# A relative-bias table read backwards in place, first scores in four PSUM banks, and a cast moved to GpSimd

## The chip, the core and the metric

The kernel runs as one program on one core of a Trainium2 chip. The metric is device time in microseconds (us) of one execution. Five engines work side by side, each through its own instructions in order, and wait for each other through semaphores: TensorE (PE, matmuls; PEld is its weight load), VectorE (DVE), ScalarE (ACT), GpSimd (POOL), and SyncE (SP), which here only issues DMA transfers. SBUF is the memory the engines work in, with 128 partitions; PSUM holds what PE writes.

## What is computed

One decoder layer over 16 sequences of 256 tokens and 256 features, float32, in three parts. Cut to what matters:

```python
# 1 attention: 16 heads of 16; the bias is added AFTER the softmax
q, k, v = x @ Wq.T, x @ Wk.T, x @ Wv.T            # per head [256, 16]; x is layer-normed first
attn = softmax(q @ k.T * 256 ** -0.5, axis=-1)
attn = attn + rel_bias_table[i - j + 255]          # by head: one value per distance i - j
x = x + layernorm(attn @ v)
# 2 mLSTM block with 4 heads of 64 over (x, ctx, ctx): gates, scan over the sequence, decay matrix
x = x + mlstm(layernorm(x), ctx, ctx)
# 3 feed-forward with ternary weights and 8-bit activations
h = silu(quant(layernorm(x)) @ tern(w_gate).T) * (quant(layernorm(x)) @ tern(w_up).T)
out = x + quant(h) @ tern(w_down).T                # quant: scale by 127 / max|row|, round, clip
```

`tern(w)` is w divided by the mean of |w|, rounded and clipped to -1, 0, 1. The bias matrix of one head is a Toeplitz matrix: row and column enter only by their difference.

## The kernel before

**Order of the work.** Each engine's program is written out by `run`. A table gives every step (`PE_SLOTS`, `ACT_SLOTS`, ... for the two batches of a pair, `PE_FFN`, ... for the feed-forward part of one batch) a number; `PAIR_AT[p]` and `FFN_AT[b]` are added, the steps are sorted by the sum, and `body` issues them in that order. The numbers only set the order; semaphores set the time. The batches go in 8 pairs. A pair's attention and mLSTM steps overlap with the next pair's projections and scores; the feed-forward steps of all 16 batches come after the last attention step, since they use its PSUM banks and its buffer `qk`.

**Projections of a batch** (`p_` steps): layer norm (`p_ln` on DVE and POOL, `p_hat` on ACT writes `xn`), transposes into `pbank` (`p_turn`), ACT copies to `xnT`, then PE makes q, k (`p_qk`, k = 0 and 1) and v (`p_v`), all three through the one bank `pbank`. Each of q and k is split into three bfloat16 parts: ACT evacuates `pbank` into the high part (L705), DVE subtracts it (L844 `rest`), ACT makes the middle part (L708), POOL the low one (L617). SP saves the parts to DRAM (`p_save`) and loads them back stacked (`p_stack`) into `qk`.

**Scores.** `s_pair` computes the scores of two heads with queries on partitions into the two banks `ps`, and DVE takes the row maxima (L847). The eight s_pair steps of a batch give the maxima, which `s_rows` turns and SP puts beside the stacked q (`s_rows` transfers). Only then `a_pair` computes the transposed scores into the two banks `pt`, and ACT takes the exponential into a ring of four `probs` buffers (L721). Values, the bias part (`a_bias`) and transposes go through the two banks `po`.

**Bias table.** SP loads all of it (3 MB, spread over partitions by distance) into a part of `x2` that is not yet in use; ACT copies it in reverse into `toep` (L701), standing in ACT's program right behind the first copy to `xnT`. PE reads `toep` as the moving operand in `a_bias`. The feed-forward weights are then loaded into the same part of `x2` (`wraw`), after that copy.

**Weights.** The dictionary `WEIGHTS` hangs the nine weight steps on to steps of batches 2 to 4: ACT sums |w| (L677), PE adds over partitions into `mbank`, DVE makes mean and scale, ACT scales (L680), DVE clips twice (L832, L834).

**Feed-forward part of a batch** (`f_` steps, two halves of 128 tokens): PE multiplies into `ps` (gate) and `pt` (up); ACT takes the silu (L778); DVE multiplies (L952), takes the row maximum (L956) and makes the scales in five small instructions (L960 to L969); ACT adds the rounding constant (L782, `f_round`), once per half; the cast to bfloat16 (`f_quant`) is done by DVE for the first half (L973) and by ACT for the second (L786). SP turns both by DMA (`f_hturn`), PE projects down into `pbank`, ACT scales (L792, `f_down`), POOL adds the residual (L643) and SP stores.

## Time and profile before

| | us |
|---|---|
| median of 3 runs | 727.7 (723.18 to 734.94) |
| the profiled execution | 719.52 |
| its span | 717.5 |
| DVE, ACT, POOL busy | 522.6, 502.1, 341.8 |
| mean granted clock of PE | 0.927 of full speed |

The span runs from the first to the last instruction of the profiled execution; some 2 us lie around it. The page gives, for each engine, the busy time and its share of the span; a busy share is a mean over stages that have different limits. Section 2 of the page cuts the span into 40 equal slices (a slice is 17.9 us); a digit is the busy share in tenths:

```profile
PE   2346888899999999999999999978897778696774
DVE  2034676677889789789878978877753787779992
ACT  1424776676776876787678678756756889968784
PEclk9586999999999999999999999999958779899897
```

PE is thin in the first four slices, nearly full until slice 29, and less full from there on, where the feed-forward part runs (from about 560 us).

### The profile page before, as it was taken

How to read it: one execution, taken by the hardware profiler on the slowest of the kernel's cores; microseconds unless marked ns; L12 is line 12 of the kernel's file. 1: busy time of each engine (PE TensorE's matmuls, PEld its weight loads, DVE VectorE, ACT ScalarE, POOL GpSimd, SP SyncE). 2: the span in 40 equal slices, each digit the busy share in tenths (PEclk: the TensorE clock that was granted, in tenths of full speed). 3: DMA queues.
4: the chain of work that ended last, by engine and by line, in shares of the span. 5: the costliest groups of instructions: out<-in, count | busy, mean ns of one | idle time of the engine just before them, and what ended most of it. 6: DMA issues, size and time to landing. Idle time of an engine off the chain costs nothing.

```text
span 717.5 us, 13932 instructions
## 1 busy us (share of the span) xinstructions
PE 601.9 (84%) x4775; PEld 405.0 (56%) x4786; DVE 522.6 (73%) x1105; ACT 502.1 (70%) x790; POOL 341.8 (48%) x494
## 2 busy tenths in 40 slices
PE   2346888899999999999999999978897778696774
PEld 1224665567766766676676667656475335353442
DVE  2034676677889789789878978877753787779992
ACT  1424776676776876787678678756756889968784
POOL 6120124625746746674583776547447341423312
PEclk9586999999999999999999999999958779899897
DMA  9378635174354536317444542732201044434463
GB/s 204 82 184 234 169 106 126 42 198 112 75 173 119 142 110 181 95 48 209 115 110 128 164 110 78 190 93 62 98 18 36 9 127 103 104 88 112 105 151 103
DMA packets 109350, 84.60 MB, mean 118 GB/s; under 512 B 50240, under 2 KB 100576, under 8 KB 109280
## 3 DMA queue, kind: packets, MB, share of 16 engines
q1 hardware_dynamic: 109280, 83.71, 45.0%
q8 instruction: 38, 0.62, 0.4%
q14 instruction: 32, 0.26, 0.1%
HBM read 53.63 MB, written 19.17 MB: 101 GB/s over the span
## 4 chain that ended last, share of the span: by engine, by line
PE 54%; DVE 18%; issue 11%; ACT 7%; DMA 5%; SPq 2%; POOL 2%; POOLq 0%; DVEq 0%; ACTq 0%
PE po L988 16%; PE pbank L988 12%; PE ps L988 8%; PE pt L988 7%; PE mbank L988 6%; DVE qmax L847 4%; DVE toep L952 3%; DMA x<-in_L_attn_rel_bias_table 2%; PE mbank L993 2%; PE po L1008 2%; ACT toep L782 2%; DVE hmax L956 2%; DVE hsq L821 1%; ACT L663 1%; PE pbank L993 1%
## 5 line engine op out<-in xcount | busy, mean ns | idle before, releaser
L847 DVE TENSOR_REDUCE qmax<-ps 128x4 f32<-128x1024 f32 x128 | 155.9, 1218 | 62.6 <-PE ps L988 61.8
L721 ACT ACTIVATE probs<-pt 128x1024 f32<-128x1024 f32 x128 | 130.5, 1019 | 70.4 <-PE pt L988 70.4
L988 PE MATMUL ps<-qk 96*128 96x256 bf16 x512 | 80.7, 281 | 25.5 <-DVE qmax L847 15.1
L617 POOL TENSOR_TENSOR parts<-rest,parts 128x512 bf16<-128x512 f32 x32 | 37.8, 1181 | 106.8 <-ACT parts L708 106.8
L988 PE MATMUL pt<-qk 99*128 99x256 bf16 x512 | 79.4, 278 | 2.5 <-DMA qk<-mT 2.0
L988 PEld LDWEIGHTS ps<-qk 96*128 96x128 bf16 x512 | 46.9, 101 | 52.3 <-DVE qmax L847 21.6
L988 PE MATMUL po<-probs,vaug 128*32 128x256 f32 x1024 | 70.0, 391 | 0.8 <-ACT probs L721 0.7
L988 PE MATMUL mbank<-mqT,cT 64*128 64x256 f32 (+1 forms) x256 | 61.6, 363 | 6.6 <-DVE cmat L907 6.5
L988 PEld LDWEIGHTS mbank<-mqT,cT 64*128 64x128 f32 x256 | 44.8, 194 | 30.7 <-DVE cmat L907 14.9
L907 DVE SCALAR_TENSOR_TENSOR cmat<-mbank,cmat 128x384 f32<-128x384 f32 x64 | 35.1, 548 | 33.5 <-ACT cmat L764 18.4
L988 PEld LDWEIGHTS pt<-qk 99*128 99x128 bf16 x512 | 44.6, 99 | 26.1 <-issue 11.5
L643 POOL TENSOR_TENSOR qk<-qk,x 128x512 f32<-128x512 f32 x16 | 20.3, 1267 | 76.0 <-ACT qk L792 76.0
L988 PE MATMUL po<-cv,cmat 128*128 128x65 f32 x384 | 50.0, 292 | 1.4 <-issue 1.4
L988 PEld LDWEIGHTS po<-cv,cmat 128*128 128x128 f32 x384 | 49.1, 209 | 3.1 <-issue 2.9
L988 PE MATMUL pt<-wtern,qk 128*128 128x512 bf16 x121 | 34.8, 407 | 16.7 <-DVE toep L952 16.2
L988 PE MATMUL pbank<-xnT,wk 128*128 128x256 f32 x128 | 32.9, 402 | 17.3 <-DVE rest L844 17.0
L952 DVE TENSOR_TENSOR toep<-qk,pt 128x1024 f32<-128x1024 f32 x32 | 39.0, 1219 | 10.2 <-issue 5.2
L988 PE MATMUL ps<-wtern,qk 128*128 128x512 bf16 x124 | 35.9, 415 | 12.5 <-ACT qk L778 12.0
L844 DVE TENSOR_TENSOR rest<-pbank,parts 128x512 f32<-128x512 f32 x32 | 21.9, 685 | 33.3 <-ACT parts L705 33.1
L639 POOL TENSOR_SCALAR_AFFINE_SELECT cmat<-cmat 128x256 f32<-128x256 f32 x64 | 28.8, 461 | 35.8 <-DVE cmat L907 35.8
L782 ACT ACTIVATE toep<-toep,plus,hscale 128x1024 f32<-128x1024 f32 x32 | 38.7, 1233 | 6.8 <-DVE hscale L969 6.8
L763 ACT ACTIVATE cmat<-gwide,gcol 128x256 f32<-128x256 f32 x64 | 32.1, 501 | 14.5 <-PE po L988 13.4
(148 smaller groups left out, 1357.9 us busy)
## 6 DMA issues: line engine op xcount, KB each, us to landing
qk_parts<-parts SPq DMA_DIRECT2D x32, 384.0 KB, 3.4
qk<-qk_parts SPq DMA_DIRECT2D x64, 192.0 KB, 4.0
qk<-qk_parts SPq DMA_DIRECT2D x64, 128.0 KB, 3.9
gwide<-gmax_rows SPq DMA_DIRECT2D x16, 512.0 KB, 4.0
xin<-in_x SPq DMA_DIRECT2D x16, 256.0 KB, 3.0
qk<-qk_parts SPq DMA_DIRECT2D x64, 64.0 KB, 3.6
xres<-in_x SPq DMA_DIRECT2D x16, 256.0 KB, 3.0
cin<-in_ctx SPq DMA_DIRECT2D x16, 256.0 KB, 3.5
```

The costliest lines, as they stand in the source:

```text
L617: pool.tensor_tensor(parts[:, k, 2, :, :], rest[:], parts[:, k, 1, :, :], ALU.subtract).then_inc(p_lo, 1)
L639: pool.affine_select(out=low, in_=low, compare_op=ALU.is_ge, fill=0.0, base=0, pattern=[[0, 2], [1, P]], channel_multiplier=-1).then_inc(m ...
L643: pool.tensor_tensor(y[b % 2], y[b % 2], x2[:, b, :, :], ALU.add).then_inc(f_y, 1)
L721: act.activation(probs[k % RING][:].rearrange("p e t s -> p (e t s)"), pt[:].rearrange("p e t s -> p (e t s)"), ACT.Exp, scale=ATT_SCALE). ...
L763: act.activation(cmat[k][:, 0:S], gwide[:, u, k, :], ACT.Exp, bias=gcol[:, 0, u, k:k + 1], scale=-1.0).then_inc(m_dec, 1)
L782: act.activation(hround[k], gu[b % 2][:, k, :], ACT.Identity, bias=plus[:], scale=hscale[b % 2][:, k:k + 1]).then_inc(f_round, 1)
L844: dve.tensor_tensor(rest[:].rearrange("p k s -> p (k s)"), pbank[:], parts[:, k, 0, :, :].rearrange("p k s -> p (k s)"), ALU.subtract).the ...
L847: dve.tensor_reduce(view(qmax, [[1, 2], [H, TT]], 2 * k), ps[:], AX.X, ALU.max).then_inc(s_max, 1)
L907: dve.scalar_tensor_tensor(out=cmat[k][:], in0=mbank[:, 0:3 * P], scalar=DH ** -0.5, in1=cmat[k][:], op0=ALU.mult, op1=ALU.mult).then_inc( ...
L952: dve.tensor_tensor(gu[b % 2][:, k, :], gs[k], pup, ALU.mult).then_inc(f_gu, 1)
L988: return pe.matmul(o, l, r, start=start, stop=stop)
L993: last = pe.transpose(bank[:, kt * S + t * P:kt * S + (t + 1) * P], src(kt, t), identf[:])
```

## The change

- **Bias table.** It is loaded straight into `toep` in two halves of 8 heads (`t_load`), and `a_bias` reads it with a step of -1. The ACT copy L701 and the semaphore `toep_done` are gone, and `x2` is not used for it.
- **Queue of SP at the start.** The first x, then Wq, Wk, Wv with a semaphore each, then the second x. The first table half stands behind all small loads and ahead of the first `p_save`, the second behind the second `p_stack` of batch 1. `p_save` is cut in two, q's parts and k's parts. PE waits for each of the three weights where it first uses it.
- **First scores.** In batch 0 the odd s_pair steps write to `pt` instead of `ps` (`scores_of`), and a step waits for the maxima up to two steps back, not one. The first `a_pair` waits for all maxima of batch 0.
- **Weights.** The nine steps get places of their own (`PE_ONCE`, `ACT_ONCE`, ...), and their loads too (`w_load`, one at a time). PE adds the sums in `pbank` ahead of `p_turn` of batch 5. The constant ones for it lie in `xq`, not in `hh`.
- **POOL.** The memset of the key rows of ones (`kones`) moves from behind the first layer norm to behind the low part of batch 0's k. The constant `minus` is gone.
- **Cast.** `f_quant` of every second half moves from ACT to POOL: `hround` minus a broadcast `plus`, 128x1024.
- **Tables.** All slot numbers are new, and `SHIFT` moves single steps in single pairs and batches.

```diff
-WEIGHTS = {
-    ("p_hat", 2, 0): ("sum", 0), ("p_turn", 2, 0): ("sum", 1), ("p_qk", 2, 0): ("sum", 2), ("p_qk", 2, 1): ("mean", 0),
-    ("p_turn", 3, 0): ("scale", 0), ("p_qk", 3, 0): ("scale", 1), ("p_qk", 3, 1): ("scale", 2),
-    ("p_ln", 4, 0): ("round", 0), ("p_qk", 4, 0): ("round", 1), ("p_qk", 4, 1): ("round", 2),
...
+PE_ONCE = [
+    (59936, "w_mean", 0),
+]
...
+ACT_ONCE = [
+    (35153, "w_sum", 0), (46565, "w_sum", 1), (50175, "w_sum", 2), (60435, "w_scale", 0), (66871, "w_scale", 1), (68601, "w_scale", 2),
+]
...
+    (5527, "f_quant", 1), (11952, "f_out", 0),
...
+SP_ONCE = [
+    (-9404, "t_load", 0), (23326, "t_load", 1), (28987, "w_load", 0), (33226, "w_load", 1), (44495, "w_load", 2),
+]
...
+SHIFT = {
...
-def run(slots, ffn_slots, body):
-    work = [(slot + PAIR_AT[p], name, p if name in PAIR_STEPS else 2 * p + u, k) for slot, name, u, k in slots for p in range(PAIRS)]
-    work += [(slot + FFN_AT[b], name, b, k) for slot, name, k in ffn_slots for b in range(B)]
+def run(slots, ffn_slots, once, shift, body):
+    work = [(slot, name, 0, k) for slot, name, k in once]
+    work += [(slot + PAIR_AT[p] + shift.get((name, u, k, p), 0), name, p if name in PAIR_STEPS else 2 * p + u, k) for slot, name, u, k in slots for p in range(PAIRS)]
+    work += [(slot + FFN_AT[b] + shift.get((name, -1, k, b), 0), name, b, k) for slot, name, k in ffn_slots for b in range(B)]
...
+        onesf = xq[:, 0, :].bitcast(F32)
...
-        toep_rev = view(x2, [[3 * P, H], [1, 3 * P]], EARLY * TT * D)
         wraw = [view(x2, [[1, KT * F]], EARLY * TT * D + i * KT * F) for i in range(3)]
...
+        def scores_of(b, k):
+            return pt if b == 0 and k % 2 else ps
...
-            for i in range(2):
-                load_x(i)
-            for w, t in ((wq, "L0_attn_Wq"), (wk, "L0_attn_Wk"), (wv, "L0_attn_Wv")):
-                sp.dma_start(w[:], a[t].rearrange("(k p) n -> p k n", p=P)).then_inc(qkv_loaded, 16)
+            load_x(0)
+            for w, t, done in ((wq, "L0_attn_Wq", wq_loaded), (wk, "L0_attn_Wk", wk_loaded), (wv, "L0_attn_Wv", wv_loaded)):
+                sp.dma_start(w[:], a[t].rearrange("(k p) n -> p k n", p=P)).then_inc(done, 16)
+            load_x(1)
             for i, t in enumerate(("L0_xattn_ig_kernel", "L0_xattn_fg_kernel")):
                 sp.dma_start(wg[:, :, i * NH:(i + 1) * NH], a[t].rearrange("(k p) n -> p k n", p=P)).then_inc(loaded, 16)
-            tab = a["L0_attn_rel_bias_table"]
...
-                    sp.wait_ge(p_lo, due(b, 2))
+                    sp.wait_ge(p_lo, due(b, 2, k + 1))
                     for half in range(2):
                         sp.wait_ge(p_stack[half][b % 2], landed(b - 2, 6))
-                    for t in range(2):
-                        sp.dma_start(scratch[b % 2, t].rearrange("r (m p) s -> p r m s", p=P), parts[:, t, :, :, :]).then_inc(p_saved[b % 2], 16)
-                    if b == 1:
-                        sp.wait_ge(toep_done, 1)
-                        for i, n in enumerate(("L0_ffn_w_gate", "L0_ffn_w_up", "L0_ffn_w_down")):
-                            w = a[n].rearrange("(k p) n -> p k n", p=P)
-                            sp.dma_start(wraw[i].rearrange("p (k n) -> p k n", n=w.shape[2]), w).then_inc(wloaded[i], 16)
...
+                elif name == "t_load":
+                    tab = a["L0_attn_rel_bias_table"]
+                    pitch = tab.shape[1]
+                    heads = slice(k * HALF, (k + 1) * HALF)
+                    rows = bass.AP(tab.tensor, k * HALF * pitch + pitch // 2 + 1, [[1, P], [pitch, HALF], [1, 3 * P]])
+                    sp.dma_start(toep[:, heads, :], rows).then_inc(toep_loaded, 16)
+                elif name == "w_load":
+                    w = a[("L0_ffn_w_gate", "L0_ffn_w_up", "L0_ffn_w_down")[k]].rearrange("(k p) n -> p k n", p=P)
+                    sp.dma_start(wraw[k].rearrange("p (k n) -> p k n", n=w.shape[2]), w).then_inc(wloaded[k], 16)
...
-                    if b == 0:
-                        key_ones()
-                    elif b == 1:
+                    if b == 1:
...
+                    if b == 0 and k == 1:
+                        pool.wait_ge(p_lo, 2)
+                        for i in range(2):
+                            pool.memset(ks[i][STACK:MROWS, :, :], 1.0).then_inc(kones, 1)
+                        pool.wait_ge(kones, 2)
...
+                elif name == "f_quant":
+                    pool.wait_ge(f_round, due(b, TT, k + 1))
+                    pool.wait_ge(f_hqT[k][b % 2], landed(b - 2, 1))
+                    pool.tensor_tensor(hq[b % 2][k], hround[k], view(plus, [[0, F]]), ALU.subtract).then_inc(f_hq[k], 1)
...
-                        act.wait_ge(toep_loaded, 16)
-                        act.activation(toep[:], view(x2, [[3 * P, H], [-1, 3 * P]], EARLY * TT * D + 3 * P - 1), ACT.Copy).then_inc(toep_done, 1)
...
+                elif name == "w_sum":
+                    act.wait_ge(wloaded[k], 16)
+                    act.activation(wtern[:, k, :], wraw[k], ACT.Abs, accum_out=wabs[:, k:k + 1]).then_inc(wabs_done, 1)
+                elif name == "w_scale":
+                    act.wait_ge(wmean_done, 2)
+                    act.activation(wraw[k], wraw[k], ACT.Identity, bias=plus[:], scale=wscale[:, k:k + 1]).then_inc(wround, 1)
...
-                elif name == "f_quant":
-                    act.wait_ge(f_round, due(b, TT, k + 1))
-                    act.wait_ge(f_hqT[k][b % 2], landed(b - 2, 1))
-                    act.activation(hq[b % 2][k], hround[k], ACT.Identity, bias=minus[:]).then_inc(f_hq[k], 1)
...
-                    dve.tensor_reduce(view(qmax, [[1, 2], [H, TT]], 2 * k), ps[:], AX.X, ALU.max).then_inc(s_max, 1)
+                    dve.tensor_reduce(view(qmax, [[1, 2], [H, TT]], 2 * k), scores_of(b, k)[:], AX.X, ALU.max).then_inc(s_max, 1)
...
-            pe.wait_ge(qkv_loaded, 16 * 3)
...
+                    if b == MEAN_AT:
+                        pe.wait_ge(wmean_done, 1)
...
+                    pe.wait_ge((wq_loaded, wk_loaded)[k], 16)
...
-                    pe.wait_ge(s_max, due(b, HP, k))
+                    pe.wait_ge(s_max, due(b, HP, k if b else k - 1))
                     for e in range(2):
                         for t in range(TT):
-                            last = mm(ps[:, e, t, :], qs[b % 2][0:STACK, 2 * k + e, t * P:(t + 1) * P], ks[b % 2][0:STACK, 2 * k + e, :])
+                            last = mm(scores_of(b, k)[:, e, t, :], qs[b % 2][0:STACK, 2 * k + e, t * P:(t + 1) * P], ks[b % 2][0:STACK, 2 * k + e, :])
...
+                    if b == 0 and k == 0:
+                        pe.wait_ge(s_max, HP)
...
-                        pe.wait_ge(toep_done, 1)
+                        pe.wait_ge(toep_loaded, 32)
...
-                                last = mm(po[j * VW:(j + 1) * VW, 0, g * S:(g + 1) * S], both, toep[:, h, c:c + S], kt == 0, kt == TT - 1)
+                                last = mm(po[j * VW:(j + 1) * VW, 0, g * S:(g + 1) * S], both, view(toep, [[-1, S]], (h + 1) * 3 * P - 1 - c), kt == 0, kt == TT - 1)
...
+                elif name == "w_mean":
+                    pe.wait_ge(wabs_done, 3)
+                    pe.wait_ge(ones_set, 1)
+                    pe.wait_ge(p_vaug, MEAN_AT)
+                    mm(pbank[:, 0:3], onesf, wabs[:]).then_inc(wsum_done, 1)
```

**ACT at the start.** ACT's rows of before, from its first activation on (`xn` is the layer-normed x, `xnT` its transpose, `parts` the bfloat16 parts of q and k):

```order
L685 ACTIVATE xn<-xin,pshift,prstd 128x256 x2
L698 ACTIVATE xnT<-pbank 128x512
L701 ACTIVATE toep<-x 128x6144
L705 ACTIVATE parts<-pbank 128x512
L708 ACTIVATE parts<-rest 128x512
L705 ACTIVATE parts<-pbank 128x512
L708 ACTIVATE parts<-rest 128x512
```

and of the change, at the same place:

```order
L743 ACTIVATE xn<-xin,pshift,prstd 128x256 x2
L756 ACTIVATE xnT<-pbank 128x512
L760 ACTIVATE parts<-pbank 128x512
L743 ACTIVATE xn<-xin,pshift,prstd 128x256 x2
L763 ACTIVATE parts<-rest 128x512
L760 ACTIVATE parts<-pbank 128x512
L763 ACTIVATE parts<-rest 128x512
```

The table copy no longer stands between the first `xnT` and the first `parts`; batch 1's `xn` has moved up between the first high part and the first middle part.

**PE at the first scores.** PE's rows of before, from batch 1's projections on (`pbank<-xnT,wq` and `wk` are `p_qk`, `wv` is `p_v`, `ps<-qk` is an s_pair step, x20 being five of them):

```order
L988 MATMUL pbank<-xnT,wq 128x256 x4
L988 MATMUL pbank<-xnT,wk 128x256 x4
L988 MATMUL ps<-qk 128x256 x20
L988 MATMUL pbank<-wv,xnT 128x256 x4
L988 MATMUL ps<-qk 128x256 x8
L993 MATMUL pbank<-identf,xn 128x128 x4
L988 MATMUL ps<-qk 128x256 x4
L1047 MATMUL ps<-identb,mparts 48x128 x2
```

and of the change:

```order
L1045 MATMUL pbank<-xnT,wq 128x256 x4
L1045 MATMUL ps<-qk 128x256 x4
L1045 MATMUL pbank<-xnT,wk 128x256 x4
L1045 MATMUL pt<-qk 128x256 x4
L1045 MATMUL ps<-qk 128x256 x4
L1045 MATMUL pt<-qk 128x256 x4
L1045 MATMUL ps<-qk 128x256 x4
L1045 MATMUL pbank<-wv,xnT 128x256 x4
L1045 MATMUL pt<-qk 128x256 x4
L1050 MATMUL pbank<-identf,xn 128x128 x4
L1045 MATMUL ps<-qk 128x256 x4
L1045 MATMUL pt<-qk 128x256 x4
```

The eight s_pair steps of batch 0 now alternate between the two pairs of banks, and batch 1's k projection has moved behind the first of them.

**ACT late in the feed-forward part.** ACT's rows of before (`toep<-toep` is `f_round`, `qk<-toep,minus` is the cast, `qk<-pbank` is `f_down`, `qk<-ps` the silu):

```order
L782 ACTIVATE toep<-toep,plus,hscale 128x1024 x2
L786 ACTIVATE qk<-toep,minus 128x1024
L792 ACTIVATE qk<-pbank,ostep 128x256 x2
L778 ACTIVATE qk<-ps,gstep 128x1024
L782 ACTIVATE toep<-toep,plus,hscale 128x1024 x2
L778 ACTIVATE qk<-ps,gstep 128x1024
L786 ACTIVATE qk<-toep,minus 128x1024
L792 ACTIVATE qk<-pbank,ostep 128x256 x2
```

and POOL's rows of the change, at the end of its program (`qk<-toep,plus` is the cast, `qk<-qk,x` the residual sum `f_out`):

```order
L705 TENSOR_TENSOR qk<-toep,plus 128x1024
L708 TENSOR_TENSOR qk<-qk,x 128x512
L705 TENSOR_TENSOR qk<-toep,plus 128x1024
L708 TENSOR_TENSOR qk<-qk,x 128x512
L705 TENSOR_TENSOR qk<-toep,plus 128x1024 x2
L708 TENSOR_TENSOR qk<-qk,x 128x512 x3
```

The cast has left ACT, where it stood beside `f_down`, and stands on POOL between the residual sums.

## Rows read from the trace of the kernel before

**Rows 1.** The page, busy time of each engine over the span

```profile
PE 601.9 (84%) x4775; PEld 405.0 (56%) x4786; DVE 522.6 (73%) x1105; ACT 502.1 (70%) x790; POOL 341.8 (48%) x494
```

**Rows 2.** Busy time by stretch: us, PE, PEld, DVE, ACT, POOL, clock, DMA

```profile
10.00:20.00 10.00, 3.10 (x8) 2.12 (x7) 0.00 (x0) 0.00 (x0) 4.83 (x6) 0.81 1.03 230
...
60.00:80.00 20.00, 13.39 (x71) 9.80 (x70) 11.57 (x19) 11.88 (x18) 3.36 (x6) 0.82 0.63 148
...
209.00:273.00 64.00, 61.70 (x549) 44.09 (x548) 54.69 (x123) 48.13 (x87) 40.18 (x60) 1.00 0.47 127
```

**Rows 3.** Timeline of the start: start us, length us, engine, line, instruction, idle before

```profile
4.43 1.65 SPq L482 DMA_DIRECT2D x<-in_L_attn_rel_bias_table  x1
...
9.60 3.50 PE L988 MATMUL pbank<-xnT,wq 128*128 128x256 f32 x8 [0.69 <-ACT xnT L698]
...
22.12 5.32 ACT L701 ACTIVATE toep<-x 128x6144 f32<-128x6144 f32 x1 [12.57 <-DMA x<-in_L_attn_rel_bias_table]
...
27.35 0.58 ACT L705 ACTIVATE parts<-pbank 128x512 bf16<-128x512 f32 x1
...
28.71 3.78 PE L988 MATMUL pbank<-xnT,wk 128*128 128x256 f32 x8 [15.61 <-DVE rest L844]
...
46.42 0.67 PE L988 MATMUL ps<-qk 96*128 96x256 bf16 x4 [2.12 <-issue]
```

**Rows 4.** Timeline, the first score pairs and the first pair of probabilities

```profile
48.41 1.03 PE L988 MATMUL ps<-qk 96*128 96x256 bf16 x4 [1.32 <-DVE qmax L847]
...
56.37 3.62 PE L988 MATMUL pbank<-wv,xnT 128*128 128x256 f32 x8
...
65.05 1.23 DVE L847 TENSOR_REDUCE qmax<-ps 128x4 f32<-128x1024 f32 x1 [0.19 <-PE ps L988]
...
73.30 0.60 PE L988 MATMUL pt<-qk 99*128 99x256 bf16 x4
```

**Rows 5.** The memset of the key rows on POOL, from the same timeline

```profile
6.51 6.96 POOL L577 MEMSET qk<- 3x4096 bf16 x2
```

**Rows 6.** Single lines: ns min/median/max, first and last start, forms

```profile
L677 ACT ACTIVATE wtern<-x x3: 1896/1897/1909, 58.5 to 67.9; 128x2048 bf16<-128x2048 f32 x3
...
L680 ACT ACTIVATE x<-x,plus,wscale x3: 2084/2088/2101, 85.4 to 94.6; 128x2048 f32<-128x2048 f32 x3
...
L832 DVE TENSOR_SCALAR x<-x x3: 1216/1216/1217, 91.6 to 128.5; 128x2048 f32<-128x2048 f32 x3
```

**Rows 7.** Bias matmuls by form: count, busy us, mean ns of one, idle before

```profile
L988 PE MATMUL po<-toep,vaug 128*32 128x256 f32 x512 | 30.9, 382 | 0.0
```

**Rows 8.** Busy time by stretch in the feed-forward part, columns as in rows 2

```profile
580.00:600.00 20.00, 15.18 (x77) 8.31 (x77) 15.57 (x32) 19.02 (x27) 10.06 (x11) 0.93 0.44 118
...
600.00:620.00 20.00, 16.58 (x99) 10.50 (x100) 16.28 (x33) 19.91 (x28) 2.67 (x4) 1.00 0.40 101
...
680.00:700.00 20.00, 15.91 (x93) 8.63 (x94) 19.07 (x31) 17.89 (x21) 3.80 (x3) 1.00 0.57 139
```

**Rows 9.** Timeline of ACT: the cast behind the copy of the projection

```profile
629.94 0.84 ACT L792 ACTIVATE qk<-pbank,ostep 128x256 f32<-128x256 f32 x2 [3.54 <-PE pbank L988]
...
630.66 1.15 ACT L786 ACTIVATE qk<-toep,minus 128x1024 bf16<-128x1024 f32 x1
```

**Rows 10.** Timeline of POOL and DVE: two instructions side by side

```profile
667.89 1.27 POOL L643 TENSOR_TENSOR qk<-qk,x 128x512 f32<-128x512 f32 x1
...
667.90 1.81 DVE L973 TENSOR_SCALAR qk<-toep 128x1024 bf16<-128x1024 f32 x1
```

**Rows 11.** Single lines, columns as in rows 6: DVE's cast and POOL's low part

```profile
L973 DVE TENSOR_SCALAR qk<-toep x16: 677/694/1810, 572.5 to 705.6; 128x1024 bf16<-128x1024 f32 x16
...
L617 POOL TENSOR_TENSOR parts<-rest,parts x32: 1151/1160/1386, 29.4 to 461.8; 128x512 bf16<-128x512 f32 x32
```

**Rows 12.** Timeline of DVE: the step before rounding, batches 11 and 15

```profile
675.94 0.16 DVE L969 SCALAR_TENSOR_TENSOR hscale<-hrec,hstep 128x2 f32<-128x2 f32 x1
...
704.17 0.16 DVE L969 SCALAR_TENSOR_TENSOR hscale<-hrec,hstep 128x2 f32<-128x2 f32 x1
```

More of the change, by code:

```diff
@@ L30 @@
 EARLY = 4
+MEAN_AT = 5
 PAIRS = B // 2
@@ L42 @@
 LOADED = 16 * 9
-IDENTS, FILLED = 7, 7
+IDENTS, FILLED = 6, 7
 MROWS = STACK + NPART
@@ new lines @@
+    (8906, "s_pair", 0, 1), (11618, "p_qk", 1, 1), (12297, "s_pair", 0, 2), (13810, "s_pair", 0, 3), (14793, "s_pair", 0, 4), (16448, "s_pair", 0, 5),
+    (17993, "s_pair", 0, 6), (18757, "s_pair", 0, 7), (19130, "s_parts", 0, 0), (22517, "s_pair", 1, 0), (24484, "s_pair", 1, 1),
+    (25805, "s_pair", 1, 2), (28889, "s_pair", 1, 3), (29018, "s_pair", 1, 4), (29795, "s_pair", 1, 5), (30523, "s_pair", 1, 6),
+    (33146, "s_pair", 1, 7), (34256, "s_parts", 1, 0), (36153, "a_mix", 0, 0), (41251, "m_centre", 0, 0), (45468, "a_mix", 0, 1),
@@ L289, in build @@
         ostep = [sb(f"ostep{i}", [P, TT]) for i in range(2)]
-        toep_rev = view(x2, [[3 * P, H], [1, 3 * P]], EARLY * TT * D)
         wraw = [view(x2, [[1, KT * F]], EARLY * TT * D + i * KT * F) for i in range(3)]
-        onesf = view(hh, [[1, P]])
         gmax_rows = nc.dram_tensor("gmax_rows", (GROWS, S), F32, kind="Internal").ap()
@@ L567, in _ @@
             pool.memset(plus[:], ROUND).then_inc(idents, 1)
-            pool.memset(minus[:], -ROUND).then_inc(idents, 1)
-            pool.wait_ge(idents, 5)
+            pool.wait_ge(idents, 4)
             for t in (identf, identb):
@@ L572, in _ @@
                                    pattern=[[-1, P]], channel_multiplier=1).then_inc(idents, 1)
-            def key_ones():
-                pool.wait_ge(p_rstd, 1)
-                for i in range(2):
-                    pool.memset(ks[i][STACK:MROWS, :, :], 1.0).then_inc(kones, 1)
-                pool.wait_ge(kones, 2)
             def gate_weights():
@@ L652, in body @@
                     pool.tensor_tensor(x2[:, b, :, :], hh_rows, x2[:, b, :, :], ALU.add).then_inc(m_x2, 1)
-            run(POOL_SLOTS, POOL_FFN, body)
+            run(POOL_SLOTS, POOL_FFN, POOL_ONCE, SHIFT["POOL"], body)
         @block.scalar
@@ L673, in body @@
             def body(name, b, k):
-                step, i = WEIGHTS.get((name, b, k), (None, 0))
-                if step == "sum":
-                    act.wait_ge(wloaded[i], 16)
-                    act.activation(wtern[:, i, :], wraw[i], ACT.Abs, accum_out=wabs[:, i:i + 1]).then_inc(wabs_done, 1)
-                elif step == "scale":
-                    act.wait_ge(wmean_done, 2)
-                    act.activation(wraw[i], wraw[i], ACT.Identity, bias=plus[:], scale=wscale[:, i:i + 1]).then_inc(wround, 1)
                 if name == "p_hat":
@@ L796, in body @@
                         act.activation(xh[:, t, :], xh[:, t, :], ACT.Identity, bias=plus[:], scale=xscale[:, t:t + 1]).then_inc(q_round, 1)
-            run(ACT_SLOTS, ACT_FFN, body)
+            run(ACT_SLOTS, ACT_FFN, ACT_ONCE, SHIFT["ACT"], body)
         @block.vector
@@ L979, in _ @@
             dve.memset(gbias[:], 0.0).then_inc(gzero, 1)
-            run(DVE_SLOTS, DVE_FFN, body)
+            run(DVE_SLOTS, DVE_FFN, DVE_ONCE, SHIFT["DVE"], body)
         @block.tensor
```

208 lines of the change are left out of this document (126 added, 82 removed).

## The prediction

> **What bounds the kernel now.** I read the busy shares of the page first: PE is busy 84% of the span and the next engine, DVE, 73% [rows 1]. That does not say where time can be had, so the second view is the busy time by stretch. Between 209 and 273 us PE is busy 61.7 of 64 us at full clock while DVE has 54.7 and ACT 48.1 [rows 2]: the attention and mLSTM stage is bound by PE, and a microsecond freed elsewhere is worth little there. The start is different: PE is busy 3.1 us between 10 and 20 us and still only 13.4 of 20 between 60 and 80 [rows 2]. In the feed-forward part a third pattern holds. From 580 to 620 us ACT is busy 38.9 of 40 us and DVE 31.9; from 680 to 700 DVE has 19.1 of 20 and ACT 17.9 [rows 8]. So ACT bounds the first half of that part and DVE, with ACT close behind, the end of it. Outside the middle stage the question is what an engine waits for, and that is read from the timeline.
>
> **The start, step by step.** The first q projection begins at 9.60 and is done at 13.10, but its evacuation by ACT (L705) starts at 27.35 [rows 3]. Between them ACT stands before the table copy: 12.57 us idle until the table has landed, then 5.32 us of copying [rows 3]. Everything else of batch 0 hangs on L705, and PE's next matmul, at 28.71, had waited 15.61 us for it [rows 3]. The change takes the copy and the wait out of ACT's program. L705 can then start at 13.1, which is 27.35 - 13.10 = **14.2 us** earlier, and the chain behind it up to the first s_pair at 46.42 keeps its length, so that step comes at about 32.
>
> What could be late next? The whole table needs 17.7 us, from its issue at 4.43 to the start of the copy at 22.12 [rows 3]. The first half is issued behind the small loads, at about 9 us by my estimate from that row, and needs half of the time, so it lands near 18. The k projection ends at 28.71 + 3.78 - 14.2 = 18.3 [rows 3], and the save of k's parts, which ends the chain, comes behind that, with the queue empty. Cost nothing; if the half were in the way after all, 9 us at most. Batch 1's xn now stands on ACT ahead of the first middle part; it delays only the low part of q, and k's comes later. The memset on POOL lasts 6.96 us [rows 5] and now follows k's low part, from about 21.5 on. Ahead of batch 1's low part PE and ACT have the v projection, a transpose, the q projection and the copies of them to do, some 7 us, so it just fits; without that cover it delays batch 1's save by up to 7 us, and batch 0's eight score steps hide that. I take nothing for either. SP's split save and the separate weight waits are worth under 1 us and are left out.
>
> **First scores.** From the first s_pair at 46.42 to the end of the last maxima at 65.05 + 1.23 = 66.28 the eight steps need 19.9 us, 2.5 each, though DVE's reduction is 1.23 [rows 3, 4]. PE waits 1.32 us for the maxima and then needs 1.03 at its half clock [rows 4]: the two engines take turns because both use `ps`. With `pt` as a second buffer the turns overlap. From below DVE bounds the stage: 8 x 1.23 and one subtraction and layer norm are about 11.5 us. From above PE does: 8 x 1.03, v's projection at 3.62 and k's, which has moved in here, at 3.78 [rows 3, 4], together 15.7. Some waits remain, and the first probabilities come, as now, 7 us after the last maxima (73.30 - 66.28 [rows 4]). So 19.9 becomes 12 to 18; I take 17, **3 us**, nearer to the PE side, since k's projection used to lie ahead of this stretch and its chain now runs through it (range 1.5 to 8).
>
> **Weights.** They add no work: three sums of 1.90, three scalings of 2.09 and six DVE passes of about 1.22 us, 19.3 us together [rows 6]. They leave the start and the first pair, and go to pairs 0 to 2, where PE is full. Queued behind each is an exponential on ACT or a row maximum on DVE. DVE has 9 us free per pair, ACT 16 [rows 2], so most is covered; an instruction of 2 us just as PE wants a bank is not. I put **2 us** on it; bare it is 19.
>
> **Table read backwards.** 512 bias matmuls, 30.9 us busy, 0.38 each [rows 7]. No row shows PE reading in reverse. ACT does: its copy of 6144 elements in 5.32 us is 0.87 ns an element in reverse [rows 3], against 0.93 for the forward sum of 2048 in 1.90 [rows 6]. By this nearest row the price is nothing. The other bound is half speed, 31 us on the engine that bounds.
>
> **The cast.** ACT loses 16 casts of 1.15 us, 18.4 us [rows 9]. In the ACT-bound first 60 us, some 5 batches, that is worth nearly all of it, 5 us. Once more, around 630, the cast stands behind `f_down`, which had waited 3.54 us for PE's projection [rows 9]; on POOL it need not, which I count 3 us. In the last batches the step before rounding recurs every (704.17 - 675.94) / 4 = 7.1 us [rows 12] with DVE nearly full, so nothing. That makes 8 us, between 0 and 18. On POOL a TENSOR_TENSOR of 512 elements with bfloat16 out takes 1.16 us [rows 11], so 1024 take 2.3. POOL is busy 2.7 to 10 of 20 us there [rows 8] and has room. For the last batch the cast lies on the end of the chain: 2.3 - 1.15, some 1 us lost. Net **7 us**.
>
> What speaks against it is in [rows 10]: DVE's cast of the other half started at 667.90 beside a POOL addition of 1.27 us and took 1.81 us where the median is 0.69 [rows 11], so it stood until POOL was done. A POOL cast of 2.3 us can hold DVE's cast or its scale steps longer than the 1.27 us additions do. If one DVE instruction per batch meets it for half its length, 16 x 1.15 = 18 us go on DVE, more than the gain. I keep the gain because DVE's program has the two multiplications and two maxima of the next batch, 4.9 us that read at most one operand from SBUF, at the time at which POOL casts. The Trainium skill ("SBUF — State Buffer", section "SBUF: two separate sides") states that one pair of ports is held exclusively by either a GpSimd instruction or a VectorE one in a two-port mode or with two SBUF inputs, for the whole instruction. Taken for every batch this makes the cast's sum +11 us, not -7. The 1.81 us agree with it.
>
> **Sum.** 719.5 (the profiled execution) - 14.2 - 3 + 2 - 7 = 697.3. The profiled execution was 8.2 us under the median of the three runs; against that median I predict 727.7 - 22.2 = 705.5, say **705**.
>
> **The rivals.**
> - *The cast gives nothing or costs*: DVE held by POOL, as above. Sum of the start alone, 727.7 - 15 = 712; with 5 us of blocking 717. For: [rows 10] and DVE's 19.1 of 20 us [rows 8]. Against: the order.
> - *The weight work falls on PE's path* in the full stage: 8 to 19 us instead of 2, so 711 to 722. Against: 9 and 16 us free per pair.
> - *The reverse read is slow* (the other side): at half speed 705 + 31 = 736, slower than before. It decides from 22.7 us on, which is 0.71 us on each group of 16 matmuls that takes 30.9 / 32 = 0.97, a factor of 1.73. For: it is on the bounding engine and untested; against: ACT's reverse read.
> - *The start is not what it seems*: the transfers would set the first s_pair anyway, so under half of the 14 us comes. Then 713 to 716. Against: PE and DVE are idle and the chain of 14 us has only the table in it.
> - *More than I count*: scores at DVE's rate (8) and 14 of the cast's 18 us: 690 to 695.
>
> **How the numbers follow.** Forecast (697 to 711): 0.62. More: 0.08. Cast nothing: 0.12. Weights exposed: 0.08. Transfers at the start: 0.04. Reverse read slow: 0.06, half of it beyond 2%. The range 693 to 719 leaves out the slow read and the ends of the others. 2% is about what a measurement of this kernel can tell from no change; 727.7 x 0.98 = 713.1. Faster takes the first two, half the cast case and a third of the weights and transfers, 0.80; same 0.16; slower 0.04.
>
> **What will show it.** Right: the first parts evacuation near 13 us, first s_pair near 32, first exponential before 57; bias matmuls at 0.38 us; no idle PE around the weight steps; ACT below DVE in the feed-forward part. Wrong: bias matmuls above 0.5 us, DVE scale steps or casts of over 2 us, PE idle in pairs 0 to 2 before a probability or a score, or a first s_pair after 38.

## The result and the profile after

| | before | after |
|---|---|---|
| median, us | 725.4 (719.3 to 734.9, 4 runs) | 684.9 (682.5 to 689.7, 4 runs) |
| ratio | | 0.948, 95% interval [0.938, 0.957] |
| profiled execution, its span | 719.5, 717.5 | 683.9, 682.1 |
| mean granted clock | 0.927 | 0.954 |

The ratio compares means and leaves out one execution of before, the one of 734.9 us, as slow; without it the two kernels are 38 us apart. The medians over all executions are 40 us apart, and the parts below are added up to that. I had predicted 22 us, and 685 lies below my range. Of the 40 us, 35.4 are between the two profiled spans; the rest is that the profiled execution of before was 5.9 us shorter than its median and that of after 1.0.

The busy line of the page after, which answers [rows 1]:

```profile
PE 590.3 (87%) x4775; PEld 399.4 (59%) x4786; DVE 530.9 (78%) x1105; ACT 477.6 (70%) x773; POOL 369.2 (54%) x509
```

ACT has lost 24.5 us, POOL has gained 27.4, DVE 8. PE is busy 11.6 us less for nearly the same matmuls, at a higher mean clock. Where the 35.4 us lie is read from the starts of exponentials of the attention (`probs<-pt`, eight for each batch) and from the ends of the traces. "Batch 4" stands for the first exponential of batch 4:

| us | before | after | difference | predicted |
|---|---|---|---|---|
| start to the first exponential | 73.94 | 54.09 | -19.9 | -17.2 |
| first exponential of batch 0 to batch 4 | 111.1 | 110.9 | -0.2 | +2 for this and the next three together |
| batch 4 to batch 12, four pairs | 244.6 | 239.7 | -4.8 | |
| batch 12 to batch 14 | 62.6 | 56.6 | -6.0 | |
| batch 14 to the last exponential | 54.5 | 54.9 | +0.4 | |
| last exponential to the end | 170.8 | 165.8 | -5.0 | -7 |

So the start and the feed-forward part came nearly as forecast, and the attention stage, in which I expected a small loss, gave 10.6 us.

**The start.** The timeline after, in its columns start, duration, engine and line; these rows answer [rows 3] and [rows 5]:

```profile
7.63 0.43 SPq L550 DMA_DIRECT2D onorm<-n_L_xattn_outnorm_weight  x1
8.10 0.43 SPq L603 DMA_DIRECT2D toep<-in_L_attn_rel_bias_table  x1
13.20 0.60 ACT L760 ACTIVATE parts<-pbank 128x512 bf16<-128x512 f32 x1 [3.87 <-PE pbank L1045]
15.37 1.15 POOL L673 TENSOR_TENSOR parts<-rest,parts 128x512 bf16<-128x512 f32 x1 [1.85 <-ACT parts L763]
16.55 5.51 SPq L570 DMA_DIRECT2D qk_parts<-parts  x2
21.73 6.96 POOL L677 MEMSET qk<- 3x4096 bf16 x2
28.77 1.15 POOL L673 TENSOR_TENSOR parts<-rest,parts 128x512 bf16<-128x512 f32 x1
31.64 1.01 PE L1045 MATMUL ps<-qk 96*128 96x256 bf16 x4 [5.72 <-issue]
```

The evacuation is at 13.20 instead of 27.35, the first score step at 31.64 instead of 46.42, 14.8 us earlier for 14.2 predicted. The memset nearly fits: batch 1's low part behind it starts at 28.77, as soon as it ends, some 0.8 us after ACT's middle part was there (27.31 + 0.63). The row of 5.51 us is two saves that the view has merged, q's parts at 16.55 and k's at 21.70, each issued in under 0.4 us.

**The reverse read.** All 512 bias matmuls of the trace after, as minimum, median and maximum in ns; [rows 7] had a mean of 382 for the forward read:

```profile
L1045 PE MATMUL po<-toep,vaug x512: 379/379/404, 66.0 to 482.3; 128*32 128x256 f32 x171
```

It costs nothing: the mean is 382 ns here too, and 448 of the 512 take 379 ns in both traces, the rest 403 or 404. Since the profile models the ends of matmuls, the starts are the better evidence: from one bias matmul to the next the mean is 50.2 ns in both.

**Stretches.** Busy time after in the stretches of [rows 2] (PE, PEld, DVE, ACT, POOL, clock, DMA share, GB/s):

```profile
10.00:20.00 10.00, 7.08 (x17) 4.67 (x16) 1.38 (x2) 2.88 (x6) 1.81 (x4) 1.00 0.75 245
60.00:80.00 20.00, 17.94 (x168) 11.98 (x168) 9.06 (x16) 10.67 (x16) 3.16 (x6) 0.92 0.81 249
209.00:273.00 64.00, 62.61 (x576) 45.11 (x576) 56.93 (x125) 48.20 (x87) 41.37 (x66) 1.00 0.50 128
```

In the full stage PE is busy 62.6 of 64 us instead of 61.7. Over the four pairs from batch 4 to 12 PE's idle time falls from 2.1 us a pair to 1.2. These are 3.7 of the four pairs' 4.8 us; in the other 1.1 PE is busy less. Batches 12 to 14 are another matter; they come below.

### The profile page after: what moved, and what is told of

It is laid out like the page before. It is cut to its first block, busy times and chain, and to the rows that moved or that the text cites. A ratio compares the mean times of both kernels' runs of the same rounds, so it can differ in the third digit from the quotient of the medians.

```text
span 682.1 us, 13979 instructions
## 1 busy us (share of the span) xinstructions
PE 590.3 (87%) x4775; PEld 399.4 (59%) x4786; DVE 530.9 (78%) x1105; ACT 477.6 (70%) x773; POOL 369.2 (54%) x509
## 4 chain that ended last, share of the span: by engine, by line
PE 50%; DVE 14%; issue 11%; ACT 11%; DMA 8%; POOL 4%; SPq 2%; POOLq 0%; ACTq 0%; DVEq 0%
PE po L1045 14%; PE pbank L1045 9%; PE pt L1045 8%; PE ps L1045 7%; PE mbank L1045 7%; ACT toep L843 3%; PE po L1065 2%; DVE qmax L893 2%; ACT L728 2%; DVE hsq L878 2%; DMA x<-in_L_ffn_w_gate 2%; PE mbank L1050 1%; ACT probs L776 1%; ACT qk L839 1%; DMA qk<-qk 1%
## 5 line engine op out<-in xcount | busy, mean ns | idle before, releaser
L893 DVE TENSOR_REDUCE qmax<-ps 128x4 f32<-128x1024 f32 x124 | 151.0, 1218 | 44.6 <-PE ps L1045 44.2
L1045 PE MATMUL ps<-qk 96*128 96x256 bf16 x496 | 76.2, 276 | 19.9 <-issue 11.1
L1045 PE MATMUL pt<-qk 99*128 99x256 bf16 (+1 forms) x528 | 82.5, 280 | 9.6 <-ACT probs L776 4.2
L1045 PEld LDWEIGHTS pt<-qk 99*128 99x128 bf16 (+1 forms) x528 | 46.9, 100 | 38.6 <-ACT probs L776 12.0
L1045 PEld LDWEIGHTS ps<-qk 96*128 96x128 bf16 x496 | 44.5, 98 | 40.5 <-issue 17.9
L705 POOL TENSOR_TENSOR qk<-toep,plus 128x1024 bf16<-128x1024 f32 x16 | 30.9, 1933 | 50.5 <-ACT toep L843 50.5
L1045 PE MATMUL po<-cv,cmat 128*128 128x65 f32 x384 | 47.4, 283 | 0.0
L839 ACT ACTIVATE qk<-ps,gstep 128x1024 f32<-128x1024 f32 x32 | 35.6, 1111 | 13.8 <-PE ps L1045 13.7
L1045 PE MATMUL pbank<-wtern,qk 128*128 128x256 bf16 x256 | 36.6, 301 | 9.1 <-DMA qk<-qk 8.1
L760 ACT ACTIVATE parts<-pbank 128x512 bf16<-128x512 f32 x32 | 19.0, 593 | 35.0 <-PE pbank L1045 34.6
```

The source lines that it names most:

```text
L705: pool.tensor_tensor(hq[b % 2][k], hround[k], view(plus, [[0, F]]), ALU.subtract).then_inc(f_hq[k], 1)
L760: act.activation(parts[:, k, 0, :, :].rearrange("p k s -> p (k s)"), pbank[:], ACT.Copy).then_inc(p_hi, 1)
L839: act.activation(gs[k], pgate, ACT.Silu, scale=gstep[:, b, k:k + 1]).then_inc(f_gs, 1)
L893: dve.tensor_reduce(view(qmax, [[1, 2], [H, TT]], 2 * k), scores_of(b, k)[:], AX.X, ALU.max).then_inc(s_max, 1)
L1045: return pe.matmul(o, l, r, start=start, stop=stop)
```

## The experiments

All times are medians beside runs of the kernel before on the same chip: it was at 724.7 us for experiments 1, 3, 4 and 6, and at 727.0 for 2, 5, 7 and 8. The profiled execution of experiment 1 was 5.6 us over its median, so only the start is read from it, and nothing rests on its later stretches alone.

**1. The table alone.** Is the copy on ACT the whole 14 us?

```diff
-            sp.dma_start(toep_rev, bass.AP(tab.tensor, ...)).then_inc(toep_loaded, 16)
+            sp.dma_start(toep[:], bass.AP(tab.tensor, ...)).then_inc(toep_loaded, 16)
-                        act.activation(toep[:], view(x2, ...), ACT.Copy).then_inc(toep_done, 1)
+                        ... both, view(toep, [[-1, S]], (h + 1) * 3 * P - 1 - c), ...
```

> The kernel before with one edit: the bias table is loaded straight into toep, at its old place in the queue, and read backwards; the ACT copy and its two waits are gone. Theory (the ACT copy was all that held batch 0): first evacuation at 13 instead of 27.4, first exponential at 59.7 instead of 73.9, and every later milestone 14 us earlier, span about 703. Rival (the transfers would hold batch 0 anyway, here above all since the whole 3 MB stand ahead of the first save): first exponential no earlier than 66, span 709 or more. Second rival (the in-place table is worth more than its 14 us, since it frees ACT and the weight loads): span below 700.

Measured: 720.2, ratio 0.994 [0.989, 0.999]. ACT's evacuation did come at 13.51, but the first exponential only 3.8 us earlier, at 70.2. POOL shows why, in its timeline:

```profile
14.93 0.20 POOL L591 TENSOR_TENSOR pshift<-pneg,prstd 128x2 f32<-128x2 f32 x1
25.19 0.22 POOL L579 TENSOR_TENSOR wg<-wg 128x16 f32<-128x16 f32 x1 [10.07 <-DMA onorm<-n_L_xattn_outnorm_weight]
25.37 1.15 POOL L614 TENSOR_TENSOR parts<-rest,parts 128x512 bf16<-128x512 f32 x1
```

POOL waits 10 us for the last small vector, which stands behind the 3 MB of the table in SP's queue, and q's low part waits behind POOL's wait. The trace of before had this chain already, in rows that the prediction doesn't use:

```profile
25.02 0.22 POOL L582 TENSOR_TENSOR wg<-wg 128x16 f32<-128x16 f32 x1 [9.85 <-DMA onorm<-n_L_xattn_outnorm_weight]
29.39 1.15 POOL L617 TENSOR_TENSOR parts<-rest,parts 128x512 bf16<-128x512 f32 x1 [4.15 <-ACT parts L708]
```

Without ACT's copy POOL could have made the low part at 25.2, 4.2 us before 29.39, and 3.8 us is what experiment 1 gained. Two chains of nearly one length ended at the same place; with one gone the other holds.

**2. The table and its place in the queue.** The same kernel, with the first half of the table behind the small loads and the second behind the last stack load of batch 1:

```diff
-            sp.dma_start(toep[:], bass.AP(tab.tensor, ...)).then_inc(toep_loaded, 16)
             for t, n in ((gamma, ...), (beta, ...), (onorm, ...)):
                 sp.dma_start(t[:], ...).then_inc(loaded, 16)
+            load_table(0)
...
                     stack(b, k)
+                    if b == 1 and k == 1:
+                        load_table(1)
...
```

> The kernel before with the table loaded straight to its place and read backwards, no copy, and now also the queue changed: the first half of the table behind the small loads, the second behind the last stack load of batch 1. The same edits without the queue gave 720.2. The first exponential of the kernel before was at 73.94, of that one at 70.18. If the place in the queue is the other half of the 14 us (GpSimd then no longer waits for small vectors behind 3 MB of table), q's low part comes at 15 to 17 us instead of 25 and the first exponential at 59 to 62. If those 12 to 14 us survive to the end in the old order, the total is 708 to 712; if the old order gives them back, as it seems to when batches start earlier than it was made for, the total stays at 718 to 722. I expect 711.

Measured: 713.0, ratio 0.980 [0.974, 0.986]. POOL's rows at the same place:

```profile
15.19 0.22 POOL L586 TENSOR_TENSOR wg<-wg 128x16 f32<-128x16 f32 x1
15.86 1.15 POOL L621 TENSOR_TENSOR parts<-rest,parts 128x512 bf16<-128x512 f32 x1 [0.45 <-ACT parts L709]
```

The low part starts 9.5 us earlier, the first score step is at 31.42 (after: 31.64), and the first exponential at 58.3, 15.7 us before that of the kernel before. Copy and queue together are the start's gain, and without the queue the copy is worth 3.8; the queue without the copy wasn't tried. The split save of the change shows no gain on top: q's save goes out early, at 16.55, but the stack loads wait for k's as well and start at 24.45, where this kernel, with both saves one behind the other at 20.45, starts them at 24.15.

But only 14 us of 15.7 reach the median, and in the profiled executions 717.5 - 711.6 = 5.9. The stretch from batch 12 to 14 took 67.5 us in this one. Its stretches of 4 us there:

```profile
465.00:469.00 4.00, 4.00 (x47) 2.35 (x45) 2.92 (x10) 3.53 (x5) 0.41 (x1) 1.00 0.65 146
469.00:473.00 4.00, 1.79 (x12) 1.26 (x11) 2.05 (x4) 2.46 (x5) 3.87 (x3) 0.80 0.74 159
473.00:477.00 4.00, 4.00 (x25) 2.05 (x25) 1.61 (x3) 1.71 (x3) 3.77 (x4) 0.50 0.19 62
477.00:481.00 4.00, 4.00 (x16) 2.72 (x14) 1.47 (x5) 1.71 (x3) 1.31 (x4) 0.50 0.15 43
481.00:485.00 4.00, 4.00 (x28) 2.32 (x27) 1.69 (x2) 1.42 (x2) 1.33 (x4) 0.50 0.77 154
```

PE, full until then, stands for 2.2 us, and the granted clock falls to 0.50, 1.2 GHz, for 12 us. The kernel before has the same wait; here are its rows on PE and on SP's queue (the last stack load of the half, the transpose of the maxima, the score step):

```profile
480.11 0.42 SPq L500 DMA_DIRECT2D qk<-qk_parts  x1
481.20 0.29 PE L1047 MATMUL ps<-identb,mparts 128*48 128x128 bf16 x2
483.98 1.01 PE L988 MATMUL ps<-qk 96*128 96x256 bf16 x4 [2.49 <-issue]
```

and its stretches of 4 us:

```profile
481.00:485.00 4.00, 1.51 (x10) 0.98 (x8) 1.81 (x3) 2.46 (x5) 3.92 (x3) 0.84 0.74 164
485.00:489.00 4.00, 4.00 (x31) 2.45 (x31) 1.94 (x4) 1.71 (x3) 3.77 (x4) 0.73 0.20 64
489.00:493.00 4.00, 4.00 (x41) 2.86 (x40) 3.03 (x7) 3.04 (x5) 2.34 (x8) 1.00 0.56 127
```

It is the first score step of batch 15, for which the stack loads are issued until 480.5. The profile calls the releaser "issue", but it has the landings too: the last of these loads lands at 483.89, and the step starts at 483.98. In all ten traces of the table below the step starts 0.09 us after that landing. In the earlier pairs the old order has a q projection of the next pair between the maxima's transpose and this step (the programs show it for batches 11 and 13), and PE is busy while the loads land. Behind the last pair there is no next one, so the wait is bare. The change puts an `m_head` and an `a_pair` there, and PE's row after is

```profile
455.12 0.60 PE L1045 MATMUL ps<-qk 96*128 96x256 bf16 x4 [0.43 <-issue]
```

Ten profiled executions bear on this. Six have the old order at this place, four the new:

| kernel | PE's wait before the step | mean clock, batch 12 to 14 | batch 12 to 14, us |
|---|---|---|---|
| table alone (1) | 2.44 | 0.90 | 67.6 |
| table and queue (2) | 2.21 | 0.91 | 67.5 |
| before | 2.49 | 0.97 | 62.6 |
| all code, old order (3) | 2.57 | 0.97 | 62.3 |
| old order late (4) | 2.75 | 0.97 | 62.5 |
| cast alone (5) | 2.34 | 1.00 | 60.5 |
| after, and (6), (7), (8) | under 1 | 1.00 | 56.5 to 56.8 |

Nearly the same wait costs 0, 2 or 7 us of clock on top of its own length. At clock 1.00 the old order is 3.9 us longer than the new: 2.3 for the wait, 1.2 for the usual difference of a pair, 0.4 not attributed. That makes up the 6.0 us: 3.9 and 2.1 of clock. That the order is behind them, and not the code, experiment 3 shows: with all code edits and the old order this stretch takes 62.3 us. To move only this step, later in the old order and earlier in the new, wasn't tried, so that within the order it is this one wait is read from the ten traces and not shown by an edit. Why the clock answers differently stays open. One thing goes with it: in both traces that lose 7 us PE also stood for 1.3 and 1.4 us before a `pt<-qk` step some 23 us earlier, and in the other four it stood there for at most 0.5.

**3. All code, old order.** The changed kernel with the steps of all engines in the order of before. The old slot numbers are put in beside the new ones (in another unit, the order is the same), the weight steps stand where they stood, and both table halves come directly behind the small loads:

```diff
-MEAN_AT = 5
+MEAN_AT = 3
...
+SP_ONCE = [(-99999, 't_load', 0), (-99998, 't_load', 1), ...]
...
+OLD_PE = [(-12140.51, 'p_turn', 0, 0), ...]      # and so for every engine
+EARLY_OLD, LATE_OLD, FFN_OLD = True, True, True
...
+        use_old = EARLY_OLD if p < 2 else LATE_OLD
+        for slot, name, u, k in (old if use_old else slots):
+            at = OLD_PAIR_AT[p] if use_old else PAIR_AT[p] + shift.get((name, u, k, p), 0)
```

> All code edits of the change (table, four banks, cast on POOL, split save), but every engine in the order of before: the old slot numbers for all steps, no single shifts, the weight steps where they were (PE's sum ahead of batch 3's transposes). Theory (the 10.5 us that the change gains between the first and the last exponential are the order's): that stretch takes 472 to 473 us as before, and the span is about 698. Rival (they come from the code: table, banks, cast): the stretch takes 462 to 464 and the span is under 690.

Measured: 733.0, ratio 1.014 [1.009, 1.019], where I expected some 700. The same instructions are 48 us slower in this order than in the new one, and a little slower than before. The start keeps 11.7 us; the attention stage is 480.3 us long (462.2 after; I expected 472 to 473), and the stretch behind the last exponential 188.1 (165.8). The steady pairs from batch 6 to 12 take 61.3 us each, as before (61.1), and not the 59.5 to 60.6 of after, so their gain is the order's.

So all code edits together gain nothing in the old order, and the order is a term of its own. Two things limit what its 48 us say. The code isn't without effect in the old order: table and queue alone gain 14 us (experiment 2). And 188.1 us isn't a property of the order alone: behind the last exponential this kernel and that of experiment 5 have the same steps in the same order, and there they took 178.5, at a mean clock of 0.87 instead of 0.83. Why they differ by 9.6 us stays open.

**4. Old order late.** The new order in the pairs 0 and 1, the old one from pair 2 on and in the feed-forward part. The edit is that of experiment 3 with another choice; three of the weight steps stand somewhat later than in the change:

```diff
+EARLY_OLD, LATE_OLD, FFN_OLD = False, True, True
```

> The change with the old order of before for pairs 2 to 7 and for the feed-forward part; pairs 0 and 1 and the weight steps as in the change. Theory (the steady pairs are faster through their order): from the first exponential of batch 4 to the last of batch 15 about 361 us, as before, not 351 as in the change; the first exponential near 54; behind the last exponential 168 to 171 us. Rival (moving the weight work out of pair 0 made the rest faster): 351 to 353 in that stretch. In both the span is under 700.

Measured: 772.5, ratio 1.066 [1.058, 1.075]. Most of that is the seam: the two orders don't meet, and batches 2 to 8 take 79.5 us a pair. The total, which I expected under 700, says nothing. What can be read is behind the seam: 61.3 us a pair from batch 8 to 12, where after has 59.7 and before 61.0. The steady 1.3 to 1.6 us are the order's and not the code's, as in experiment 3. Behind the last exponential it takes 185.2 us, where I expected 168 to 171.

**5. The cast alone**, in the kernel before:

```diff
-    ..., (124022, "f_round", 1), (144289, "f_quant", 1), (214463, "f_down", 0),     # ACT
+    (144289, "f_quant", 1),                                                         # POOL
...
```

> The kernel before with one edit: the cast of every second half of the quantised rows on GpSimd instead of ScalarE, at the place where the older order has it. Two theories. (A) The cast's gain is there whatever the order: the stretch behind the last exponential was 170.8 us before and falls by 7 to 15, and the time falls to 710 to 718. (B) It is there only in an order that makes room: the older order with the GpSimd cast and all other edits had 188.1 us there, 17 more than before. Then this kernel is at 735 to 745, with VectorE's own cast of the other half at 1.5 us or more where it lies beside GpSimd's. I hold B, at 738. The start and the attention stage keep their lengths in both.

Measured: 734.4, ratio 1.015 [1.007, 1.023]; it costs, some 7 us of the medians. The stretch behind the last exponential goes from 170.8 to 178.5 us, less than the 188 that I expected. DVE beside POOL's cast, in this kernel's timeline:

```profile
616.77 1.89 POOL L645 TENSOR_TENSOR qk<-toep,plus 128x1024 bf16<-128x1024 f32 x1 [1.53 <-ACT toep L787]
617.54 1.15 DVE L925 TENSOR_SCALAR nrme<-nrm 128x8 f32<-128x8 f32 x1
618.73 0.17 DVE L927 SCALAR_TENSOR_TENSOR nrm<-nrme 128x8 f32<-128x8 f32 x1
```

An instruction on 8 elements takes 1.15 us and ends with POOL's cast; the one behind it takes 0.17. Summed over the trace from the last exponential on, as the excess of over 0.3 us above the shortest of the same kind, DVE is held 8.5 us beside this cast, and 2.2 us in the changed kernel. The Trainium skill ("SBUF — State Buffer", section "SBUF: two separate sides") has one of the two engines hold a pair of ports exclusively for a whole instruction, and the rows agree. How much of it is paid depends on the order. The rest is in ACT's rows, first the rounding of before and then that of this kernel:

```profile
L782 ACT ACTIVATE toep<-toep,plus,hscale 128x1024 f32<-128x1024 f32 x32 | 38.7, 1233 | 6.8 <-DVE hscale L969 6.8
```

```profile
L787 ACT ACTIVATE toep<-toep,plus,hscale 128x1024 f32<-128x1024 f32 x32 | 38.7, 1232 | 19.8 <-DVE hscale L974 13.1 <-POOL qk L645 6.6
```

ACT got rid of 18.3 us of casts and waits 13 us more before the same roundings. Half of that, 6.6 us, is a single wait for POOL's cast, and it is so long because in this order the cast stands behind four instructions of the mLSTM part, of which these are the first and then the cast:

```profile
662.42 1.66 POOL L651 TENSOR_TENSOR hrstd<-hvar,mhalf 128x8 f32<-128x8 f32 x1 [3.16 <-DVE hvar L933]
668.17 1.91 POOL L645 TENSOR_TENSOR qk<-toep,plus 128x1024 bf16<-128x1024 f32 x1
```

**6. The cast back on ACT**, in the changed kernel:

```diff
-    (5527, "f_quant", 1), (11952, "f_out", 0),                          # POOL
+    ..., (6048, "f_round", 1), (8200, "f_quant", 1), (11077, "f_down", 0),   # ACT
...
```

> The change with the cast of every second half back on ACT, late in its batch's steps (ahead of the next steps that lie behind it in the order), all else as in the change. Theory (ACT bounded only part of the feed-forward part, the rest is DVE's): the stretch behind the last exponential takes 168 to 172 us instead of 165.8, that is 2 to 6 us more. Rival (ACT bounds all of it): 175 to 184. Rival (POOL's cast holds DVE and gains nothing): 162 to 166.

Measured: 696.5, ratio 0.963 [0.956, 0.970]. The stretch behind the last exponential is 180.8 us, 15 more than after. The medians are 11.6 us apart. In the new order the cast on POOL is worth 12 to 15 us, in the old one it costs 7 to 8: the sign hangs on the order. The new order was not made for the cast on ACT either, so neither number is the cast's own price. The changed kernel with the old order in the feed-forward part alone wasn't tried.

**7. Both casts on DVE**, in the changed kernel:

```diff
-    (5527, "f_quant", 1), (11952, "f_out", 0),                                # POOL
+    ..., (5161, "f_scale", 0), (6387, "f_quant", 0), (7110, "f_quant", 1),    # DVE
...
```

> The changed kernel with both casts of a batch on VectorE, GpSimd's one taken away. If GpSimd's cast holds VectorE for about its own length per batch, VectorE gains as much as it takes over and the stretch behind the last exponential (165.8 us) stays within 3 us. If it runs beside it mostly free, VectorE gets 16 casts of 0.69 us, 11 us, of which the VectorE-bound part (about 10 of 16 batches) shows 7: 173 us, total 692. With the cast on ScalarE it was 180.8. I expect 172 us and a total of 691.

Measured: 685.3, ratio 0.943 [0.938, 0.948]: not to be told from after. Its profiled stretch behind the last exponential is 170.7, 4.9 us more than after, where I expected 6 to 7. DVE's casts after, and in this kernel:

```profile
L1029 DVE TENSOR_SCALAR qk<-toep 128x1024 bf16<-128x1024 f32 x16 | 13.3, 829 | 2.1 <-ACT toep L843 1.9
```

```profile
L1029 DVE TENSOR_SCALAR qk<-toep 128x1024 bf16<-128x1024 f32 x32 | 24.1, 756 | 4.1 <-ACT toep L843 3.9
```

Sixteen more casts cost DVE 10.8 us, 0.68 each. What counts is that ACT is free of the cast; that it is POOL that takes it brings at most those 4.9 us, and the medians don't show them. In the profiled execution they are offset ahead of the casts: from batch 14 to the last exponential, where the two kernels have the same steps, this one took 50.3 us at a mean clock of 0.92 and after 54.9 at 0.84. So a difference of 5 us in one stretch of one execution is no more than two executions can show by their clock.

**8. First scores in two banks**, in the changed kernel:

```diff
-            return pt if b == 0 and k % 2 else ps
+            return ps
-                    pe.wait_ge(s_max, due(b, HP, k if b else k - 1))
+                    pe.wait_ge(s_max, due(b, HP, k))
```

> The changed kernel with the first scores of batch 0 in one buffer only (two banks), as before; order and all else as changed. The stretch from the first maxima to the end of the last ones in batch 0 was 14.3 + 1.2 us with four banks; with two it should go back towards the 17.9 + 1.2 of before. If four banks are worth what I predicted (3 us), the first exponential comes 3 to 4 us later than at 54.1 and the total is 688; if PE's clock and the projections set that stretch, it moves by less than 1 us and the total stays at 685.

Measured: 689.7, ratio 0.949 [0.942, 0.955]. The first exponential is at 57.8 instead of 54.1, and the profiled stretch from the first maxima of batch 0 to the last goes from 14.3 to 17.9 us. So four banks are worth some 3.6 us, against 3 predicted. The same stretch took 12.3 to 14.5 us in the four traces that have both the new order at the start and four banks, so the size is good to 2 us. The median is 4.8 us higher, in the same direction, but the two intervals overlap. PE's rows here and then after, in the middle of that stretch:

```profile
37.73 0.61 PE L1045 MATMUL ps<-qk 96*128 96x256 bf16 x4 [1.32 <-DVE qmax L893]
39.66 1.03 PE L1045 MATMUL ps<-qk 96*128 96x256 bf16 x4 [1.32 <-DVE qmax L893]
42.10 1.01 PE L1045 MATMUL ps<-qk 96*128 96x256 bf16 x4 [1.41 <-DVE qmax L893]
```

```profile
37.70 0.61 PE L1045 MATMUL pt<-qk 96*128 96x256 bf16 x4 [0.88 <-DVE qmax L893]
39.52 1.01 PE L1045 MATMUL ps<-qk 96*128 96x256 bf16 x4 [1.21 <-DVE qmax L893]
```

With two banks the 1.32 us of [rows 4] are back before each step; with four they are shorter, and the projections fit between.

## Why the prediction was right and wrong

- **The copy and its wait, -14.2.** Right in size: the first score step came 14.8 us earlier. The working was incomplete, since it held that "the chain of 14 us has only the table in it", and it was luck that the move in the queue made up for that. A second chain of the same length, small vectors behind the table, POOL's wait for them, q's low part, stood beside it, and without the move in SP's queue 3.8 us would have come (experiment 1). I had priced at nothing what the move does for POOL, since I read ACT's wait only. The rival that under half of the 14 us comes was given 0.04; with the copy alone it is what happened.
- **First scores, -3.** 3.6 by experiment 8. The whole stretch from the first score step to the first `a_pair` fell from 26.9 to 21.4 us; the other 1.9 us are not attributed.
- **Weights, +2.** Batches 0 to 4 take 110.9 us instead of 111.1. What the weight steps cost there and what the order gave cannot be told apart; nothing near the 19 us of bare cost appears.
- **Reverse read, 0.** Right: a mean of 382 ns in both directions.
- **The cast, -7.** The change's stretch was 5.0 us shorter. The number was near by luck, the reasons were not: I had worked out 7 from the trace of the old order, and in the old order the cast costs 7 to 8 us; in the new one it is worth 12 to 15 against ACT. POOL's cast was put at 2.3 us, twice the half size, and takes 1.89. My rival of DVE held by POOL is real, 8.5 us of it in the old order, and the new order keeps 2.2.
- **The order, taken at nothing.** This is the step that failed. The sum had no term for the new tables and for `SHIFT`; I treated them as the means by which the named steps move, and wrote of the attention stage only that a microsecond freed elsewhere is worth little there. It gave 10.6 us where the sum had +2: 4.8 over four steady pairs, and 6.0 at one place, where PE no longer waits 2.5 us for stack loads and its clock no longer falls. Experiment 3 shows that both are the order's, and with 48 us between the two orders of the same code how heavy the term can be. None of the rivals had it either.
- **The basis.** The profiled execution of before was 6 to 8 us under its median, and I carried the difference over unchanged. The after has its profiled execution 1 us under its median. Before spreads over 16 us and after over 7. A wait whose cost in clock varies by 7 us would do that to the kernel before; that is argued from the table of ten executions, not shown.

In a sum: 22.2 predicted, 2.7 more at the start, 12.6 more in the attention stage, 2 less behind it, and some 5 by the basis, are the 40.5 us.

## What to carry to other kernels

An order is a term of the sum. Where a change brings new slot numbers for every engine, look at PE's waits of before at the odd places, the last pair above all, where a filler that covers a landing in every other pair is missing, and price the wait and the clock behind it. When a wait is taken away, ask for the second chain that ends at the same place, also on an engine whose own idle time seems harmless; and judge a moved instruction together with its order, since the same cast moved the time by some 7 us up in one order and by 12 to 15 down in the other.
